# A fused decoder kernel on one core: VectorE copies the low halves of early weight chunks out of PSUM in the first stage

**Profile.** How to read it: one execution, slowest core, us unless ns; L and a number is a source line. 1 busy time by engine, 2 the same in 40 slices (tenths; PEclk the granted TensorE clock), 3 DMA queues, 4 the chain that set the end, 5 groups by cost and what they waited for, 6 DMA issues and landing times. The chain is left out here.

```text
span 2795.9 us, 28366 instructions
## 1 busy us (share of the span) xinstructions
PE 2257.2 (81%) x9928; PEld 1007.7 (36%) x9928; DVE 1867.0 (67%) x2565; ACT 1301.7 (47%) x2221; POOL 1220.0 (44%) x596
## 2 busy tenths in 40 slices
PE   3566665789978888789978888689978898799989
PEld 1221112345533223345434223344444222355544
DVE  5678876798874655798884663798894672644431
ACT  5445554455542454454443354455553355244431
POOL 2677862896642011696563011397671201211121
PEclk7777777999988999899988999799988899899989
DMA  5675512322214112232215012222215002121111
GB/s 195 182 224 186 192 43 80 119 70 84 91 51 83 43 30 67 102 100 72 82 45 115 32 20 80 84 94 83 81 67 109 37 13 57 69 91 61 61 57 60
DMA packets 74365, 238.47 MB, mean 85 GB/s; under 512 B 10912, under 2 KB 27808, under 8 KB 55024
## 3 DMA queue, kind: packets, MB, share of 16 engines
q1 hardware_dynamic: 48880, 152.76, 18.0%
q10 hardware_dynamic: 25344, 83.90, 9.3%
HBM read 190.35 MB, written 41.68 MB: 83 GB/s over the span
## 5 line engine op out<-in xcount | busy, mean ns | idle before, releaser
L2108 DVE TENSOR_REDUCE nm<-PS 128x1 f32<-128x512 f32 x512 | 333.2, 682 | 206.8 <-PE PS L1012 205.4
L1607 POOL TENSOR_TENSOR ys<-ys,region 128x1024 f32<-128x1024 f32 x128 | 346.5, 2707 | 150.4 <-DVE region L1821 150.4
L416 PE MATMUL PS<-ht,pair 128*128 128x512 bf16 x768 | 303.7, 395 | 120.6 <-PEq L433 56.1
L1618 POOL TENSOR_TENSOR region<-region 128x1024 f32<-128x1024 f32 x128 | 366.4, 2864 | 70.9 <-DMA region<-xd_d 54.1
L1497 ACT ACTIVATE region<-PS 128x1024 f32<-128x1024 f32 x256 | 258.2, 1022 | 240.1 <-PE PS L1023 235.2
L1817 DVE TENSOR_TENSOR_SCAN region<-region 128x1024 f32<-128x1024 f32 x96 | 329.7, 3434 | 13.7 <-ACT region L1248 10.9
L1658 POOL TENSOR_TENSOR region<-region 128x512 f32<-128x512 f32 x128 | 203.0, 1595 | 249.1 <-DVE region L1843 244.0
L417 PE MATMUL PS<-ht,pair 128*128 128x512 bf16 x768 | 303.2, 395 | 0.0
L418 PE MATMUL PS<-ht,pair 128*128 128x512 bf16 x768 | 302.5, 394 | 0.0
L1012 PE MATMUL PS<-region 96*128 96x512 bf16 x512 | 216.3, 430 | 83.6 <-DVE nm L2108 81.1
L1023 PE MATMUL PS<-region 99*128 99x512 bf16 x512 | 206.7, 425 | 38.7 <-ACT region L1497 36.9
(11 more groups left out here) (225 smaller groups left out, 4199.7 us busy)
## 6 DMA issues: line engine op xcount, KB each, us to landing
pair<-pair_d SPq DMA_DIRECT2D x96, 1024.0 KB, 5.2
region<-xd_d ACTq DMA_DIRECT2D x128, 256.0 KB, 3.4
pair<-chunks ACTq DMA_DIRECT2D x24, 1024.0 KB, 7.5
pair_d<-pair ACTq DMA_DIRECT2D x24, 1024.0 KB, 4.8
region<-stk_d SPq DMA_DIRECT2D x120, 128.0 KB, 5.8
stk_d<-region SPq DMA_DIRECT2D x20, 384.0 KB, 3.0
xt<-x SPq DMA_DIRECT2D x4, 1024.0 KB, 6.1
x_d<-xt SPq DMA_DIRECT2D x4, 1024.0 KB, 4.4
```

The source lines that it names most:

```text
L416: nc.tensor.matmul(dst, l(0), r(0), start=start, stop=False)
L1607: nc.gpsimd.tensor_tensor(y, y, mem.bx[:, i % 2], ALU.add).then_inc(s_["y_acc"], 1)
L1618: nc.gpsimd.tensor_tensor(mem.bx[:, i % 2], mem.du[:, NE * u:NE * (u + 1)], mem.bb[:, s % 2].unsqueeze(1).to_broadcast([P, NE, S]), ALU.mu ...
L2108: nc.vector.tensor_reduce(nm1[:, c % 2, i:i + 1], src, AX.X, ALU.max, negate=True).then_inc(*Af.one())
```

**Old kernel.**

| | before |
|---|---|
| median of three executions | 2800.01 us |
| profiled execution, its own time / its span | 2797.71 us / 2795.9 us |
| busy over the span | TensorE 81%, VectorE 67%, ScalarE 47%, GpSimd 44% |
| granted TensorE clock, mean | 0.886 |
| 105 to 145 us (parts of the queries) | VectorE 35.84, ScalarE 22.85, GpSimd 28.84, TensorE 27.44 us busy of 40 |
| 180 to 226 us (score rows, chunks by TensorE) | VectorE 33.39, ScalarE 20.98, GpSimd 25.23, TensorE 36.16 us busy of 46 |
| 226 to 300 us (score rows, scan) | VectorE 64.78, GpSimd 62.13, ScalarE 42.65, TensorE 46.94 us busy of 74 |
| L1219, ScalarE's copies of low halves | 40 copies, median 597 ns, from 105.1 to 225.1 us |

**Computes.**

```python
x = x + attn(layernorm(x), w_qkv, b_qkv, w_out, b_out)          # 32 heads of 16, 8 groups
x = x + ssm(ctx, layernorm(x), in_proj_w, conv_w, ..., D)       # z is the normalised x
x = x + block(layernorm(x), wq, wk, wv, wo, ..., we1, we2)      # 16 heads of 128, top 2 of 4 experts

def step(state, xs):                      # the state space recurrence, 16 states, 512 channels
    d_t, B_t, C_t, u_t = xs
    dA = jnp.exp(d_t[..., None] * A)
    state = state * dA + (d_t * u_t)[..., None] * B_t[:, None, :]
    return state, jnp.einsum('ben,bn->be', state, C_t)
```

**Modification.** The helper `chunk_lo`, its four copies per chunk out of PSUM and its place in the order go from ScalarE's list to VectorE's: at the end of `parts(i)` for i from 1 to 4, once more before the row loop, and at the top of loop steps 1, 3, 5, 7 and 9. ScalarE keeps the rounding of the high halves and both DMAs; in its list nothing stands any longer between the second part of `parts(i)` and `chunk_hi(i)`.

```diff
--- before.py
+++ after.py
@@ -1211,14 +1211,6 @@
                             if m - 1 + NRAW < len(mine):
                                 raw_in(m - 1 + NRAW)
 
-                    def chunk_lo(m):
-
-                        for q in range(KC):
-                            n = KC * m + q
-                            act.wait_ge(s_["pe_split"], n + 1)
-                            nc.scalar.activation(pair[:, m % NPAIR, 1, D * q:D * (q + 1)], split_bank(n),
-                                                 ACT.Copy).then_inc(s_["pe_lo"], 1)
-
                     def load_b(s):
 
                         if s >= 2:
@@ -1433,8 +1425,6 @@
                         act.wait_ge(s_["q_rest"], i + 1)
                         nc.scalar.activation(qpt[:, i, 1], mem.qres[:, i % 2], ACT.Copy).then_inc(s_["q_part"], 1)
                         if first:
-                            if i:
-                                chunk_lo(i - 1)
                             chunk_hi(i)
 
                     if attend:
@@ -1470,12 +1460,9 @@
                         nc.scalar.activation(onp[:, g % 2, 0, g // 2], mem.on[:, g % 2], ACT.Copy).then_inc(s_["on_hi"], 1)
 
                     if first:
-                        chunk_lo(QC)
                         decays(FIRST_EARLY)
                         load_states(FIRST_EARLY + 1)
                     for j in range(JCOLS + NCOLS):
-                        if first and SPLIT_AT.get(j - 1, NCH) < SPLIT_PE:
-                            chunk_lo(SPLIT_AT[j - 1])
                         if first:
                             ahead(FIRST_EARLY + j + 1)
                         if first and j in SPLIT_AT:
@@ -2000,6 +1987,14 @@
                             if joined and s == STEPS - 2:
                                 x_stats()
 
+                    def chunk_lo(m):
+
+                        for q in range(KC):
+                            n = KC * m + q
+                            dve.wait_ge(s_["pe_split"], n + 1)
+                            nc.vector.tensor_copy(pair[:, m % NPAIR, 1, D * q:D * (q + 1)],
+                                                  split_bank(n)).then_inc(s_["pe_lo"], 1)
+
                     def parts(i):
 
                         dve.wait_ge(s_["q_part"], 2 * i + 1)
@@ -2012,6 +2007,8 @@
                                                 ALU.subtract).then_inc(s_["q_parts"], 1)
                         for k in scans[2 * i + 1] if first else []:
                             scan(k)
+                        if first and i:
+                            chunk_lo(i - 1)
 
                     def values_in():
 
@@ -2092,12 +2089,16 @@
                         dve.wait_ge(*own.now())
                         nc.vector.tensor_copy(mpt[0:n, c % 2, 2], mf[0:n, 1]).then_inc(s_["m_parts"], 1)
 
+                    if first:
+                        chunk_lo(QC)
                     norm_at = JCOLS + T + 1
                     for j in range(norm_at + T * (G1 - 1) + 2):
                         if attend and j == BE2_AT:
                             bias_out()
                         if j % JC == 0 and 0 < j <= JC * QC:
                             split_maxima(j // JC - 1)
+                        if first and SPLIT_AT.get(j - 1, NCH) < SPLIT_PE:
+                            chunk_lo(SPLIT_AT[j - 1])
                         g, r = divmod(j - norm_at, T)
                         for q in range(4):
                             if g >= 0 and r < 2 and q % 2 == 0:
```

**Effect.** Run time went up by 0.67%.

With the change the kernel takes 2817.68 us (median of four executions, 2817.37 to 2820.13) against 2799.56 us before (median of four, 2797.21 to 2802.06). The ratio of the means is 1.0067, with a 95% interval of 1.0049 to 1.0084. It is slower by 18.1 us.

The account below looks back on a forecast made before the run. The prediction took VectorE to set the pace in the first part of the first stage; +7.5 us in the parts, +7 us before the row loop and +3.5 us in it gave +18 us, 2818 us, range 2806 to 2832 us.

Parts of the forecast that it names:

- That VectorE sets the pace in the parts, and that the copies fall where it idled: First stage: VectorE busy 35.84 of 40 us, idle about 2 us per part, where the copies go; 3.8 us a block.
- That ScalarE, blocked in the store, delays VectorE: In each part ScalarE waits for VectorE's copies before decays, C row and rounding: 1.3 to 1.9 us more before VectorE resumes.
- That GpSimd gives part of it back, as the later subtraction and scan find it done: In each part, starting after GpSimd's product saves about 2.2 us on the scan and about 1 us on the subtraction.
- +2.5 us a part, three times: Net growth per part: about 5.5 us added, less what scan and subtraction save; +7.5 us in all.
- +7 us for the pair ahead of the rows: Before the row loop two blocks stand back to back; rows begin some 8 us after VectorE's last product, not 1.21 us.
- +3.5 us for the row loop: Five blocks add 2.4 us of copies each, mostly in idle time waiting for TensorE: +0.7 us each.
- That little is given back later: Behind the row loop little of the loss returns, as VectorE is busy 64.78 of 74 us there.
- The three terms: Parts +7.5 us, pair of blocks before the row loop +7 us, row loop +3.5 us; sum +18 us.
- The strongest way to the other side: GpSimd and VectorE stop colliding in both scans, ScalarE runs ahead in the row loop: 2798 us; within 0.2% had chance 0.13.

**Why the prediction was right on the time and incomplete on the cause.**

**The main cause.** The largest single share of the 18.1 us that the change added (2799.56 to 2817.68 us) is a wait behind the copies, and not the copies themselves. ScalarE used to begin the copies of a chunk 2.3 us after the subtraction that opens a part of the queries (`parts(i)`). VectorE begins them 13.5 us after it, at the end of the part, and so stands between engines that need them done. In three parts VectorE, which sets the pace there, copied for 3.97 us and then stood idle for 4.0 to 4.7 us, until two other engines had caught up at nearly the same time: ScalarE, which had waited for the copies in front of the chunk's store and had decays, its copy of the C row and the query part's copy out of PSUM and rounding still to do, and TensorE, whose projection of the next part stood behind a piece of the chunk that waits for a PSUM bank freed by the first copy. With the store moved behind the rounding alone the kernel took 2817.20 us, with the projection moved ahead of the pieces alone 2817.36 us, with both moved 2811.39 us, 6.3 us less. A part then took 15.9 us against 15.6 us before the change, so that the copies themselves cost it 0.3 us; only the first such part cost 1.8 us.

The second share is a pair of blocks that VectorE had to work off between its last scan and the first row maxima: with these two copied by ScalarE the kernel took 2812.46 us, 5.2 us less, and the maxima came 8.8 us earlier. The third is small: with only the five blocks of the row loop on VectorE the kernel took 2802.97 us, 3.2 us more than before. Each share was measured alone. They add up to 14.7 of the 18.1 us, and no run says where the other 3.4 us lie. With the loop's five blocks alone back on ScalarE the kernel took 2820.56 us, 2.9 us more than with the whole change and not less, which stays unexplained.

**That VectorE sets the pace in the parts, and that the copies fall where it idled: right.** It idled 1.99 us there before, and each block costs it 3.97 us, of which 1.40 us is the wait for the fourth piece; 3.8 us had been taken.

**That ScalarE, blocked in the store, delays VectorE: right as far as it goes, and not the whole of it.** In the changed kernel VectorE's wait after the copies was 4.39, 4.01 and 4.73 us, against the 3.3 to 3.9 us that follow from the prediction (1.99 us, and 1.3 to 1.9 us more). All but 0.30 and 0.64 us of the first and the third is ScalarE's own work behind the store, and all of the second. The step that failed is that this was taken for the only chain. Had it been, moving the store would have taken the wait away; it left it at 3.86 to 5.04 us, spent on TensorE's projection. The prediction had read VectorE's and ScalarE's lists, and not what stands behind the fourth piece in TensorE's.

**That GpSimd gives part of it back, as the later subtraction and scan find it done: right.** Behind the first two waits the subtraction fell from 1.75 to 0.69 us, and the scan behind it from 4.43 to 2.28 us. Both read two operands from SBUF, as GpSimd's product does, and they had been held until that product ended. The Trainium skill says the same of this pair of engines: "SBUF — State Buffer", in its section on the two sides of SBUF, calls the port pair they share an exclusive lock for the whole instruction, not a split of bandwidth. By that rule a subtraction that starts while GpSimd is at work should end only behind GpSimd's, and the trace agrees: with both moves it started at 120.51 us, GpSimd's product ended at 122.39 us, and it took 2.43 us, until 122.94 us.

**+2.5 us a part, three times: mis-sized.** The way from VectorE's product to the next subtraction grew by 6.3, 5.9 and 6.6 us, not by 5.5 us. Of this 3.2, 3.2 and 1.5 us came back in the subtraction and the scan behind, not 3.2 us each time, as GpSimd was at other work until 164.81 us behind the third. Net this is 10.9 us, not 7.5.

**+7 us for the pair ahead of the rows: near, a little short.** From the end of VectorE's last product to the first row maxima it was 9.5 us where it had been 1.21 us, 8.3 us more. **+3.5 us for the row loop: near.** The trace shows 4.2 us to the first split of the maxima (the first row maxima cut to bf16, inside the loop), and 3.2 us were measured with the loop's blocks alone.

**That little is given back later: only in part.** The three terms come to 23.4 us in the trace, against the forecast's 18. Of them 20.8 us are left at the gating product near the end of the stage, so that 2.6 us are given back. The profiled executions differ by 22.4 us and the medians by 18.1 us, since the profiled execution after the change lies 2.45 us above its median and the one before 1.85 us below its own. The forecast of 2818 us so came to 0.3 us of the median although its terms fell 5.4 us short of the trace; that closeness is luck.

**The strongest way to the other side**, a sum that cancels at 2798 us, needed both scans of a part to run free of GpSimd. The second, at 129.86 us, still took 4.43 us: GpSimd resumed at 129.42 us, released by VectorE's product between the two scans.

**What to carry to other kernels.**

Before moving an eviction to another engine, read three lists and not two: what the old engine has behind its wait for it, what the new engine has ahead of it, and what the producer has behind the slot that the eviction frees. When taking away one wait changes nothing, look for a second chain of the same length before giving up the theory; here each of two moves gave 0.3 to 0.5 us, within the scatter, and both together 6.3 us. If such a copy must move to the pacing engine, put the old engine's other work ahead of its wait for the copy (here by moving the store back) and the producer's next real work ahead of the piece that waits for a bank. Even so the kernel stayed 11.8 us slower than before the change. Copies placed earlier in VectorE's own list, between the two scans of a part, were not tried.

**What the runs showed of the hardware.**

GpSimd did not hold VectorE's copies from PSUM to bf16. With the change the copy at 120.11 us took 0.69 us beside GpSimd's product (120.25 to 122.60 us), and the one at 183.29 us took 0.69 us with GpSimd idle (its next work began at 186.47 us). The subtraction, with two operands from SBUF, was stretched from 0.69 to 2.43 us by the same kind of product (120.05 to 122.39 us, in the kernel with store and projection both moved). ScalarE took 0.60 us for the same copy.

TensorE's clock was low when it came out of a long wait. With the change it had been idle for 17.86 us when it began the fourth piece of the first chunk at 117.57 us. Its projection products then started 0.43 us apart (119.44, 119.87 us) and at the end of the projection 0.22 us apart (123.18, 123.40 us); 512 columns in these times are the levels of 1.2 and 2.4 GHz. In the kernel before it was the same after 7.23 us of idling (107.64 and 108.07 us, then 111.26 and 111.48 us). The mean granted clock in 105 to 145 us was 0.66 with the change and 0.77 before it.

The clock also sets how long TensorE's chain is. With the store moved alone, the twelve products of the projection took 3.2 us in the first part (119.48 to 122.69 us) and 4.4 us in the second (137.57 to 141.96 us), where more of them ran at the low level, and VectorE's waits there were 3.86 and 5.04 us.
